# Second pass of a gated-attention block: half of the channels computed with tokens on the partitions

## What was changed

Channel chunks 0 and 1 keep the old way. For chunks 2 and 3 the attention term is computed with tokens on the partitions (`token_side`): per 128 tokens three float32r matmuls of 256 columns and a fourth with two contraction rows that adds the constant. GpSimd multiplies these channels of x by rstd (a tile of 128x1024), VectorE adds the product in PSUM, ScalarE applies the leaky step in place in PSUM, and the final sum reads both halves. Once an image, matmuls through one spare bank make the row form of rstd and of the constants. The store of a tile is issued ahead of the loads, and one more slot of attention is loaded ahead. Below are the lines that the text speaks of, the rest is left out.

```diff
+        xr = stage[:, 1, :].rearrange("p (s t c) -> p s t c", s=2, t=4)
...
+        q_b = ps[:, 0:2, :]
+        half_b = ps[:, 2:6, :].rearrange("p (h f) (t c) -> p h f t c", f=2, c=CC)
+        aux_b = ps[:, 6, :]
         turn2_b = ps[:, 7, :]
...
+            for g in range(0, NS, GROUP):
+                for i in range(g, g + GROUP):
+                    q = i % X_SLOTS
+                    for h in range(2):
+                        sp.wait_ge(y_ready[h], i + 1)
+                    sp.dma_start(y_st[i], ring[:, q, :]).then_inc(y_stored[q], 16)
+                for n in range(g + X2_AHEAD, g + X2_AHEAD + GROUP):
+                    if X_SLOTS <= n < NS:
+                        q = n % X_SLOTS
+                        sp.wait_ge(y_stored[q], 16 * (n // X_SLOTS))
+                        sp.dma_start(ring[:, q, :], x_st[n]).then_inc(x2_loaded[q], 16)
+                for n in range(g + A2_SLOTS, g + A2_SLOTS + GROUP):
+                    if n < NS:
+                        q = n % A2_SLOTS
+                        sp.wait_ge(attnT_ready, n - A2_SLOTS + 1)
+                        sp.dma_start(attn2[:, q, :], attn_dram[n]).then_inc(attn2_loaded[q], 16)
...
+                xt = ring[:, i % X_SLOTS, :].rearrange("p (t c) -> p t c", t=4)[:, :, CC:C]
+                pool.tensor_tensor(xr[:, i % 2, :, :], xt, r_bc[:, b % 2, :].unsqueeze(1).to_broadcast([P, 4, CC]),
+                                   ALU.mult).then_inc(xr_ready, 1)
...
+            def token_side(i, h):
+                b = i // SB
+                if i >= 1:
+                    pe.wait_ge(y_ready[h], i)
+                if i % SB == 0 and h == 0:
+                    pe.wait_ge(Trow_ready, b + 1)
+                for t in range(2):
+                    tok = slice((2 * h + t) * P, (2 * h + t + 1) * P)
+                    bank = half_b[:, h, 1, t, :]
+                    pe.matmul(bank, attnT_hi[:, i % 3, tok], Wt_hi[:, :], start=(t == 0), stop=False, skip_group_check=True)
+                    pe.matmul(bank, attnT_hi[:, i % 3, tok], Wt_lo[:, :], start=False, stop=False, skip_group_check=True)
+                    pe.matmul(bank, attnT_lo[:, i % 3, tok], Wt_hi[:, :], start=False, stop=False, skip_group_check=True)
+                    mm = pe.matmul(bank, neg_ones[:, :], Trow[:, b % 2, :], start=False, stop=(t == 1), skip_group_check=True)
+                mm.then_inc(tok_filled[h], 1)
...
+            def channel_side(i, c):
+                b = i // SB
+                if c == 0:
+                    pe.wait_ge(x2_loaded[i % X_SLOTS], loads(x2_loaded, i))
+                    pe.wait_ge(attnT_lo_ready, i + 1)
+                    if i % SB == 0:
...
                 b = i // SB
+                if i >= 1:
+                    token_side(i - 1, 1)
+                    turn_back(i - 1, 1)
                 if i + 1 < NS:
-                    if (i + 1) % SB == 5 and b + 1 < B:
-                        pe.wait_ge(Wout_lo_ready, b + 2)
-                    turn_attn(i + 1)
-                pe.wait_ge(x2_loaded[i % X_SLOTS], loads(x2_loaded, i))
-                if i % SB == 0:
-                    pe.wait_ge(Wout_lo_ready, b + 1)
-                for c in range(CH):
-                    m = 4 * i + c
-                    if m >= 3:
-                        pe.wait_ge(z_ready, m - 2)
-                    for t in range(4):
-                        xt = ring[:, i % X_SLOTS, t * C + c * P:t * C + (c + 1) * P]
-                        pe.matmul(q_b[:, m % 3, t * P:(t + 1) * P], xt, ident[:, :], is_transpose=True,
-                                  start=(t == 0), stop=False, skip_group_check=True)
-                    if c == 0:
-                        pe.wait_ge(attnT_lo_ready, i + 1)
-                    W_hi, W_lo = (W[:, b % 2, c * P:(c + 1) * P] for W in (Wout_hi, Wout_lo))
-                    pe.matmul(q_b[:, m % 3, :], W_hi, attnT_hi[:, i % 2, :], start=False, stop=False, skip_group_check=True)
-                    pe.matmul(q_b[:, m % 3, :], W_hi, attnT_lo[:, i % 2, :], start=False, stop=False, skip_group_check=True)
-                    pe.matmul(q_b[:, m % 3, :], W_lo, attnT_hi[:, i % 2, :], start=False, stop=True, skip_group_check=True)\
-                      .then_inc(q_filled, 1)
-                    if c % 2 and i >= 1:
-                        turn_back(i - 1, c // 2)
-                    if c == 1 and i % SB == 3 and b + 1 < B:
-                        pe.wait_ge(attnT_lo_ready, i + 2)
+                    channel_side(i + 1, 0)
+                if i >= 1:
+                    token_side(i, 0)
+                turn_back(i, 0)
+                if i + 1 < NS:
+                    channel_side(i + 1, 1)
+                if i + 2 < NS:
+                    turn_attn(i + 2)
+                if b + 1 < B:
+                    if i % SB == 2:
                         weights(b + 1)
-            for h in range(2):
-                turn_back(NS - 1, h)
+                    if i % SB == 3:
+                        rows(b + 1)
+                    if i % SB == 4:
+                        constants(b + 1)
...
+            def leaky(i, h):
+                bank = half_b[:, h, 1, :, :].rearrange("p t c -> p (t c)")
+                act.wait_ge(tok_summed[h], i + 1)
+                act.activation(bank, bank, ACT.Prelu, alpha=LEAK).then_inc(tok_leaky[h], 1)
...
+                leaky(i, 0)
                 if i + 1 < NS:
-                    copy_attnT(i + 1)
-                for c in range(CH):
-                    act.wait_ge(q_filled, 4 * i + c + 1)
-                    if c == 0 and i >= 2:
-                        act.wait_ge(turned_back, 2 * i - 2)
-                    act.activation(zs[:, i % 2, c, :], q_b[:, (4 * i + c) % 3, :], ACT.Prelu,
-                                   bias=Tcol[:, b, c:c + 1], scale=rstd[:, b, c:c + 1], alpha=LEAK).then_inc(z_ready, 1)
-                    if c == 1 and i % SB == 3 and b + 1 < B:
+                    evict(i + 1, 1)
+                if i + 2 < NS:
+                    copy_attnT(i + 2)
+                if b + 1 < B:
+                    if i % SB == 2:
                         copy_weights(b + 1)
+                    if i % SB == 3:
+                        copy_rows(b + 1)
+                    if i % SB == 4:
+                        copy_constants(b + 1)
+                leaky(i, 1)
+                if i + 2 < NS:
+                    evict(i + 2, 0)
...
+            def add_x(i, h):
+                bank = half_b[:, h, 1, :, :]
+                if h == 0:
+                    dve.wait_ge(xr_ready, i + 1)
+                dve.wait_ge(tok_filled[h], i + 1)
+                dve.tensor_tensor(bank, bank, xr[:, i % 2, 2 * h:2 * h + 2, :], ALU.add).then_inc(tok_summed[h], 1)
             def finish(i, h):
-                xh = ring[:, i % X_SLOTS, 2 * h * C:2 * (h + 1) * C].rearrange("p (t c) -> p t c", t=2)
+                xh = ring[:, i % X_SLOTS, 2 * h * C:2 * (h + 1) * C].rearrange("p (t f c) -> p t f c", t=2, f=2)
                 dve.wait_ge(turned_back, 2 * i + h + 1)
-                dve.tensor_tensor(xh, back_b[:, 2 * h:2 * h + 2, :], xh, ALU.add).then_inc(y_ready, 1)
+                dve.wait_ge(tok_leaky[h], i + 1)
+                dve.tensor_tensor(xh, half_b[:, h, :, :, :].rearrange("p f t c -> p t f c"), xh, ALU.add).then_inc(y_ready[h], 1)
...
+                add_x(i, 0)
+                if i >= 1:
+                    finish(i - 1, 1)
+                finish(i, 0)
+                if i + 2 < NS:
+                    split_attn(i + 2)
+                if b + 1 < B:
+                    if i % SB == 1:
+                        scale_weights(b + 1)
+                        pair_constants(b + 1)
+                    if i % SB == 2:
                         split_weights(b + 1)
-            for h in range(2):
-                finish(NS - 1, h)
+                    if i % SB == 4:
+                        split_constants(b + 1)
+                add_x(i, 1)
+            finish(NS - 1, 1)
...
```

More of the change, by code:

```diff
@@ L31 @@
 X_SLOTS = 12
+A2_SLOTS = 8
 X2_AHEAD = 8
-A2_SLOTS = 8
-A2_AHEAD = 7
+GROUP = 1
+CM = 2
 def gated_attention_kernel(nc, x, Wq, bq, Mk, Mv, bv, gamma, beta, out):
@@ L46, in gated_attention_kernel @@
     GC = C // GROUPS
+    CC = CM * P
     STEPS = NS + LAG_GRAM + 1
-    assert CH == 4 and K == P and SB == 8
+    assert CH == 4 and K == P and SB == 8 and CM == 2
     x_st = x.rearrange("b h w c -> (b h w) c").rearrange("(s p j) c -> s p (j c)", p=P, j=4)
@@ L121, in gated_attention_kernel @@
         attn2 = sb("attn2", [P, A2_SLOTS, 4 * K])
[L122 to L125, removed]
-        MvC = sb("MvC", [P, CH, K])
-        MvS = sb("MvS", [P, CH, K])
+        attnT_hi = sb("attnT_hi", [P, 3, ST], F32R)
+        attnT_lo = sb("attnT_lo", [P, 3, ST], F32R)
+        Wc_hi = sb("Wc_hi", [P, 2, CC], F32R)
+        Wc_lo = sb("Wc_lo", [P, 2, CC], F32R)
+        Wt_hi = sb("Wt_hi", [P, CC], F32R)
+        Wt_lo = sb("Wt_lo", [P, CC], F32R)
+        MvC = sb("MvC", [P, CH, K])
```

(250 more changed lines are left out.)

## The computation

```python
x = setup (16, 64, 64, 512) float32;  C = 512, K = 128, 65536 tokens
v = (x - m_group) / sqrt(var_group + 1e-5)            # GroupNorm, 32 groups
q = v @ Wq.T + bq
attn = softmax(q @ Mk.T, axis=tokens)                 # over the 4096 tokens of an image
attn = attn / (1e-9 + attn.sum(over K))
out = attn @ Mv.T + bv
out = (out - mean) * rsqrt(var + 1e-5) * gamma + beta # mean, var over images and tokens
y = out + v                                           # v: the normalised x
result = x + where(y > 0, y, 0.2 * y)
```

## Baseline

| What | Value |
|---|---|
| time of the profiled execution / its span | 1728.65 us / 1726.9 us |
| granted TensorE clock, mean over the span | 0.984 |
| TensorE, VectorE, ScalarE, GpSimd busy, whole span | 98%, 63%, 58%, 34% |
| stores issued from 1000 to 1600 us | 89, so a tile takes 6.74 us |
| data moved from 1000 to 1600 us | 209.65 MB, 349 GB/s |
| L853 VectorE, final sum, 128x1024 (two a tile) | 1224 ns |
| L848 VectorE, remainder of the attention, 128x512 (one a tile) | 680 ns |
| L645 ScalarE, scale, bias and leaky step, 128x512 (four a tile) | 779 ns |
| L633 ScalarE, rounded attention, 128x512 (one a tile) | 598 ns |
| L354 GpSimd, subtraction of 128x512 (first pass) | 1295 ns |
| load of x, load of attention, store: issue to landing, 1000 to 1600 us | 7.5, 7.7, 5.0 us |
| chain that ended last: TensorE, DMA | 94%, 1% |

### One profiled run, no edit

One profiled execution on the slowest core, in us unless ns is written; L12 is line 12 of the kernel. 1 busy time (PEld: TensorE's weight loads), 2 busy tenths in 40 slices (PEclk: granted clock), 3 DMA queues, 4 the chain that ended last, 5 costly groups with the idle time before them and its releaser, 6 DMA issues.

```text
span 1726.9 us, 28019 instructions
## 1 busy us (share of the span) xinstructions
PE 1684.2 (98%) x10710; PEld 1373.0 (80%) x10710; DVE 1084.5 (63%) x2030; ACT 1002.7 (58%) x1545; POOL 585.9 (34%) x545
## 2 busy tenths in 40 slices
PE   6999999999999999998799999999999999999998
PEld 6677777777777777765588888888888888888887
DVE  6688888888888888866444444444444444444444
ACT  4666666666666666654255555555555555555554
POOL 0367777777777777788100000000000000000000
PEclk9999999999999999998599999999999999999999
DMA  8666666666666666656269999999999999999994
GB/s 333 215 210 213 222 218 217 216 213 217 214 213 214 222 215 217 218 202 219 80 245 347 347 354 350 344 351 351 349 351 346 350 351 349 351 349 346 351 326 171
DMA packets 94051, 473.42 MB, mean 274 GB/s; under 512 B 10320, under 2 KB 11360, under 8 KB 44768
## 3 DMA queue, kind: packets, MB, share of 16 engines
q1 hardware_dynamic: 93920, 471.65, 76.6%
HBM read 303.83 MB, written 167.77 MB: 273 GB/s over the span
## 4 chain that ended last, share of the span: by engine, by line
PE 94%; issue 2%; DVE 2%; POOL 1%; DMA 1%; ACT 1%; SPq 0%; POOLq 0%; DVEq 0%; ACTq 0%
PE ps L438 19%; PE ps L542 13%; PE ps L519 13%; PE ps L407 12%; PE ps L549 7%; PE ps L547 7%; PE ps L548 7%; PE ps L445 5%; PE ps L509 3%; PE ps L470 3%; PE ps L463 3%; POOL attn_acc L330 1%; PE ps L422 1%; DMA stage<-in_x_dram 1%; DVE bnst L757 1%
## 5 line engine op out<-in xcount | busy, mean ns | idle before, releaser
L853 DVE TENSOR_TENSOR ring<-ps,ring 128x1024 f32<-128x1024 f32 x256 | 313.4, 1224 | 455.7 <-PE ps L519 455.6
L645 ACT ACTIVATE stage<-ps,Tcol,rstd 128x512 f32<-128x512 f32 x512 | 398.6, 779 | 308.6 <-PE ps L549 308.6
L438 PE MATMUL ps<-ring,ATs 128*128 128x512 f32 x768 | 354.0, 597 | 0.6 <-ACT soft L568 0.5
L757 DVE BATCH_NORM_STATS2 bnst<-ring 128x6 f32<-128x512 f32 x512 | 316.2, 680 | 58.0 <-ACT ring L581 57.9
L542 PE MATMUL ps<-ident,ring 128*128 128x128 f32 x2048 | 307.8, 273 | 0.0
L581 ACT ACTIVATE ring<-ps 128x1024 f32<-128x1024 f32 x256 | 248.1, 1020 | 56.4 <-PE ps L407 56.1
L542 PEld LDWEIGHTS ps<-ident,ring 128*128 128x128 f32 x2048 | 247.7, 141 | 35.0 <-issue 0.2
L519 PEld LDWEIGHTS ps<-ident,stage 128*128 128x128 f32 x2048 | 238.9, 140 | 35.7 <-DVE ring L853 0.5
L519 PE MATMUL ps<-ident,stage 128*128 128x128 f32 x2048 | 265.0, 272 | 0.2 <-DVE ring L853 0.2
L407 PE MATMUL ps<-ident,stage 128*128 128x128 f32 x2048 | 247.5, 275 | 10.9 <-DMA stage<-in_x_dram 9.7
L547 PE MATMUL ps<-attnT_hi,Wout_hi 128*128 128x512 f32 x512 | 244.9, 478 | 0.0
(11 more groups left out here) (119 smaller groups left out, 1684.8 us busy)
## 6 DMA issues: line engine op xcount, KB each, us to landing
stage<-in_x_dram SPq DMA_DIRECT2D x128, 1024.0 KB, 5.0
ring<-in_x_dram SPq DMA_DIRECT2D x128, 1024.0 KB, 7.4
out_dram<-ring SPq DMA_DIRECT2D x128, 1024.0 KB, 5.0
attn_spill<-attn SPq DMA_DIRECT2D x128, 256.0 KB, 2.2
attn<-attn_spill SPq DMA_DIRECT2D x128, 256.0 KB, 7.5
ring<-in_L_conv_Wq_dram SPq DMA_DIRECT2D x1, 1024.0 KB, 8.4
ring<-in_L_conv_Mk_dram SPq DMA_DIRECT2D x1, 256.0 KB, 5.2
ring<-in_L_conv_Mv_dram SPq DMA_DIRECT2D x1, 256.0 KB, 4.3
```

Source lines behind the costliest of these rows:

```text
L438: pe.matmul(bank, ATs[:, par, c, :], ring[:, n % X_SLOTS, c * ST:(c + 1) * ST], start=(c == 0), stop=False, skip_group_check=True)
L645: act.activation(zs[:, i % 2, c, :], q_b[:, (4 * i + c) % 3, :], ACT.Prelu, bias=Tcol[:, b, c:c + 1], scale=rstd[:, b, c:c + 1], alpha=LEA ...
L757: ins = dve.bn_stats(bnst[:, s // SB % 2, c, s % SB, :], ring[:, s % X_SLOTS, c * ST:(c + 1) * ST])
L853: dve.tensor_tensor(xh, back_b[:, 2 * h:2 * h + 2, :], xh, ALU.add).then_inc(y_ready, 1)
```

## On the chip

The kernel now needs 2.9% more time.

| | before | after |
|---|---|---|
| time, median | 1727.62 us (4 runs) | 1777.01 us (4 runs) |
| ratio | | 1.0289, 95% interval 1.0276 to 1.0301 |
| stores issued from 1000 to 1600 us | 89 (6.74 us a tile) | 84 (7.14 us a tile) |
| TensorE busy, 1200 to 1300 us, at clock 1.00 | 100% | 100% |
| VectorE / ScalarE / GpSimd busy in it | 47 / 56 / 0% | 63 / 46 / 33% |

The account below looks back on a forecast made before the run. TensorE bounds the second pass and would fall to 5.8 us a tile, but the DMA queue was to bound at 6.4: 1726.6 - 43 (0.34 us x 128) + 2 for setup, about 1685 us, range 1640 to 1712.

Parts of the forecast that it names:

- TensorE bounds the pass, 6.74 us a tile: Second pass before the change: TensorE busy for all of a 100 us window at full clock, 6.74 us a tile.
- The change takes away 3.13 us and adds 2.2 us; four 256-column matmuls take 0.55 us: TensorE per tile: two chunks and eight transposes back go, sixteen 256-column matmuls come, leaving 5.8 us.
- Transfers become the bound at 6.4 us a tile: Second pass after the change: the DMA queue bounds at 6.4 us a tile and TensorE begins waiting for x.
- a ceiling of 356 GB/s, or 374 with a full queue: Transfers of 2.36 MB a tile: 6.6 us at 356 GB/s, or 6.3 us at 374.
- VectorE, ScalarE and GpSimd stay under TensorE's 5.8 us a tile, nor is the chain longer: Other engines per tile: VectorE 4.5 us, ScalarE 3.7, GpSimd 2.6; chain of sum, leaky step, final sum no longer than 5.8.
- The way to the other side that was named, late loads: Late loads reach GpSimd and TensorE in bursts; 0.1 us more a tile gives 1740 us; chance of slower 0.06.

## Looking back

### Why the prediction was wrong

The forecast was 1685 us, 43 us faster; the kernel came out 49 us slower. The main cause: the change puts a matmul of two contraction rows behind every three of 128 rows, and each time TensorE goes to the short one and back it loses 0.39 us where a matmul follows and 0.34 where transposes follow. Twice each in a tile, that is 1.46 us, or 1.46 x 128 = 187 us of TensorE time. Given 128 rows padded with zeros, the same matmul let the kernel run in 1635.6 us instead of 1777.0; the whole 187 us did not come back, since TensorE then waited 0.58 us a tile for VectorE instead of 0.10.

Point by point:

- "TensorE bounds the pass, 6.74 us a tile": right, before and after. After the change it was busy for all of a 100 us window, with 7.14 us a tile.
- "The change takes away 3.13 us and adds 2.2 us; four 256-column matmuls take 0.55 us": this is the step that failed. The row it rested on showed four matmuls that all have 128 rows. In the changed kernel such a group took 0.79 us on average, 3.17 us a tile, where sixteen matmuls among equals, at 0.12 us each, would take 1.9, and the eight transposes back took 1.18 us where they would take 0.88. Of these 1.55 us, 0.10 is a wait for VectorE ahead of the first group; the rest is the four rounds. Without them the estimate was even high, 2.2 against 1.9. The diff shows operands with two rows; the prediction counted them like the rest.
- What shows that it is the change of the row count and not the short matmul: with the two short ones of half a tile issued behind each other, the same instructions took 1680.9 us; the second of a pair cost 0.12 us. With 96 contraction rows the kernel took 1636.0 us, with 64 rows 1775.4 us (one run each).
- "Transfers become the bound at 6.4 us a tile": wrong too, though it had no part in the measured time, since TensorE held the tile at 7.14 us, above that. Before the change the DMA share was 0.98 at 349 GB/s, and dividing one by the other was taken for a ceiling of 356 GB/s, or 374 with a full queue; yet the row of the kernel before from which the full queue's share of 1.05 came showed 419 GB/s with it. The kernel with the constant padded to 128 rows moved 391 GB/s at a share of 1.01, at 6.06 us a tile, and with half of every store left out it took 3.6 us less, no more. What grew was the time from issue to landing of a store, from 5.0 to 7.4 us.
- "VectorE, ScalarE and GpSimd stay under TensorE's 5.8 us a tile, nor is the chain longer": right for their busy times (4.5, 3.3 and 2.4 us a tile measured in the changed kernel, 4.5, 3.7 and 2.6 foreseen), and in that kernel TensorE waited for VectorE only 0.10 us a tile. It was wrong for the hand-overs: with the constant padded to 128 rows a tile took 6.04 us, above the 5.8, though TensorE's own work in it is 5.5. The difference is two waits for VectorE, 0.25 us for the final sum that frees a bank and 0.33 us for the remainder of the attention. This is read from the trace; no run took the waits away.
- The way to the other side that was named, late loads, did not happen (from issue to landing a load of x took 7.0 us, before the change 7.5); the slower time came from a cost that the prediction did not have.

The Trainium skill has the rule: "TensorEngine Tiling (Array Packing)", section "Tiling Modes", says that changing the tiling mode, not just the tile, drains TensorE, and lists modes of 128, 64 and 32 rows. If the mode of a matmul follows from its contraction rows, 2 and 64 rows fall into a smaller mode and 96 into the full one. The runs at 2, 64, 96 and 128 rows agree (1777.0, 1775.4, 1636.0 and 1635.6 us); that a drain is what happens inside is the page's word, and the traces show only that the weight load no longer begins ahead of its matmul. On the transfers, the Trainium skill, "HBM Reference", section "Specifications (TRN2)", says that a core which streams alone measures well above its 358 GB/s share of a pair's bandwidth; the 391 GB/s that the padded kernel moved on one core agree.

### What to carry to other kernels

Before a short contraction (a bias row, a constant, a rank-one term) goes between full matmuls, count how often TensorE goes to it and back: here each round cost 0.34 to 0.39 us, about three whole 256-column matmuls. Pad the contraction with zero rows, or collect the short matmuls so that they follow one another. And take the cost of a matmul from a row whose neighbours look like those it will have; a DMA share near 1 with no wait on a load in the chain is no proof of a ceiling: vary the bytes to see. Nor does a low busy share clear an engine: VectorE, 71% busy in the padded kernel, still held up TensorE twice a tile by when it handed over.

### What the runs showed of the hardware

- A matmul of 256 float32r columns costs 0.12 us among others of 128 rows. Entering and leaving one of 2 or 64 rows adds 0.39 us ahead of another matmul and 0.34 us ahead of transposes; at 96 rows it adds nothing.
- A second 2-row matmul right behind the first costs 0.12 us: the two pay the change once.
- The mean share of busy DMA engines is no measure of what is left. It was 0.98 at 349 GB/s, 0.92 at 330, 1.01 at 391 and 0.89 at 305 with half of each store gone. Mixed loads and stores went on to 391 GB/s.
